# A two-layer interaction tower with an MLP: x loaded for two chunks at a time, picks in other banks, another last layer

## The edit

`LOADS` now has chunks 4 and 5 as one entry, so that GpSimd gathers all of chunk 5 and four columns of chunk 6 before it loads `x` for both. The matmuls that pick `x` of chunks 2 and 3 write other banks, ScalarE takes the picks of a chunk one step earlier in its program, and VectorE adds chunk 0's layer 1 after chunk 2's layer 0 products. In the last chunk layer 1 is contracted in whole matmuls of 128 rows into one bank, and ScalarE applies the relu straight from it. The output of the first 492 samples is weighted by VectorE and summed by one matmul with ones; for the last 20 samples the second MLP layer is turned round (samples on the partitions, bias by a matmul of one row), VectorE forms relu, weight and sum in one instruction, and a 32x32 transpose puts the sums in a row. The output is stored in two parts.

```diff
-JOINT = 6
-LOADS = [(PICKED,), (PICKED + 1,)] + [(c, c + 1) for c in range(JOINT, CH - 1, 2)] + [(CH - 1,)]
+LOADS = [(c, c + 1) for c in range(PICKED, CH - 1, 2)] + [(CH - 1,)]
...
-        x_ps = [acc1[1] + spare + acc1[0][:1], acc0 + acc1[1] + spare[:1], spare[::-1] + acc1[1] + spare[1:],
-                spare + acc1[0] + spare[:1]]
+        x_ps = [acc1[1] + spare + acc1[0][:1], acc0 + acc1[1] + spare[:1], acc0 + spare + acc1[1][:1],
+                acc0 + spare + acc0[:1]]
...
         def pair_at(c):
-            return WIDTHS[c - 1] if c % 2 else 0
+            return NC if c % 2 else 0
...
@@ gpsimd: load @@
-                if first // 2 >= XS:
-                    pool.wait_ge(prod_ready, unit1((first // 2 - XS) * 2 + 1, U1 - 1) + 1)
+                if LOADS[n][-1] >= 2 * XS:
+                    pool.wait_ge(prod_ready, unit1(LOADS[n][-1] - 2 * XS, U1 - 1) + 1)
...
-            for c in range(1, PICKED + 1):
+            for c in range(1, PICKED + 2):
                 gather(c, 0, GATHERS[c])
-            gather(PICKED + 1, 0, AHEAD)
+            gather(PICKED + 2, 0, AHEAD)
...
@@ tensor: contract1, mlp_y, pick, the loop @@
-                    for half in halves(squares):
-                        ins = nc.tensor.matmul(acc1[c % 2][half][:, 0:WIDTHS[c]], w1_sb[half_of(half), t, :],
-                                               prod[half_of(half), u % RING, n, 0:WIDTHS[c]],
+                    for half in halves(squares) if c < CH - 1 else (0,):
+                        rows = half_of(half) if c < CH - 1 else slice(0, P)
+                        ins = nc.tensor.matmul(acc1[c % 2][half][:, 0:WIDTHS[c]], w1_sb[rows, t, :],
+                                               prod[rows, u % RING, n, 0:WIDTHS[c]],
...
-                for m in range(M2):
-                    pe.wait_ge(h2_ready, part * M2 + m + 1)
-                    ins = nc.tensor.matmul(y_ps[0:1, lo:hi], wt3_sb[:, m:m + 1], h2_sb[:, m, lo:hi],
-                                           start=(m == 0), stop=(m == M2 - 1))
-                ins.then_inc(y_mm, 1)
+                pe.wait_ge(rows_set, 2)
+                pe.wait_ge(weighted_ready, 1)
+                nc.tensor.matmul(y_ps[0:1, 0:LATE], ones[:, :], weighted[:, 1, :],
+                                 start=True, stop=True).then_inc(y_mm, 1)
...
-                    if c >= 2 and a == POS - 1:
+                    if c == 3 and a == POS - 1:
                         pe.wait_ge(x_ready[c], 1)
...
                 if c == 2:
-                    pe.wait_ge(cur1_added, 1)
+                    pe.wait_ge(h_added, 3)
                     pick(3)
-                    pe.wait_ge(x_ready[3], 4)
...
+                            if c == 1:
+                                pe.wait_ge(h_added, 2)
                             pick(c + 1)
+                        if c < 3:
                             pe.wait_ge(x_ready[c + 1], POS)
...
-                            mlp_y(0)
+                            mlp_y()
+                            pe.wait_ge(rows_set, 4)
+                            pe.wait_ge(h2_ready, M2)
+                            nc.tensor.matmul(late_ps[0:LAST, 0:H2], one_row[:, :], b2_row_sb[:, :],
+                                             start=True, stop=False)
...
             mlp_h1(1, 1)
-            pe.wait_ge(h2_ready, M2)
-            pe.wait_ge(y_ready, 1)
-            mlp_h2(1)
-            mlp_y(1)
+            for k in range(M1):
+                pe.wait_ge(h1_ready, M1 + k + 1)
+                ins = nc.tensor.matmul(late_ps[0:LAST, 0:H2], h1_sb[:, k, LATE:], wt2_sb[:, k, :],
+                                       start=False, stop=(k == M1 - 1))
+            ins.then_inc(late_mm, 1)
...
@@ scalar: take_cur1, the loop @@
+                if c == CH - 1:
+                    nc.scalar.activation(cur1[:, c % 2, 0:WIDTHS[c]], acc1[c % 2][0][:, 0:WIDTHS[c]], ACT.Relu
+                                         ).then_inc(cur1_ready, 1)
+                    return
...
             take_x(0)
             take_h(0)
+            take_x(1)
             for c in range(CH):
                 if c + 1 < CH:
-                    if c + 1 < PICKED:
-                        take_x(c + 1)
                     take_h(c + 1)
+                    if c < 2:
+                        take_x(c + 2)
...
@@ vector: add_behind, the loop, the end @@
-                for n in range(PICKED - 2, CH - 1):
+                for n in range(1, CH - 1):
                     if unit1(n, U1 - 1) + RING - 1 == u:
                         add_cur1(n)
...
                         add_behind(unit0(c + 1, U0))
+                        if c == 1:
+                            add_cur1(0)
...
-                if c < PICKED - 2 or c == CH - 1:
-                    add_cur1(c)
+            dve.wait_ge(h2_ready, M2)
+            nc.vector.tensor_scalar(weighted[:, 0, :], h2_sb[:, 0, 0:LATE], wt3_sb[:, 0:1], None,
+                                    ALU.mult).then_inc(first_weighted, 1)
+            dve.wait_ge(first_weighted, 1)
+            nc.vector.scalar_tensor_tensor(weighted[:, 1, :], h2_sb[:, 1, 0:LATE], wt3_sb[:, 1:2],
+                                           weighted[:, 0, :], ALU.mult, ALU.add).then_inc(weighted_ready, 1)
             sum_cur1(CH - 1)
+            dve.wait_ge(late_mm, 1)
+            nc.vector.scalar_tensor_tensor(late_sb[:, :], late_ps[0:LAST, 0:H2], 0.0, wt3_row_sb[:, :],
+                                           ALU.max, ALU.mult, accum_out=y_column[0:LAST, 0:1]
+                                           ).then_inc(late_done, 1)
+            dve.wait_ge(late_done, 1)
+            nc.vector.transpose(y_row[:, :], y_column[:, :]).then_inc(late_turned, 1)
```

More of the change, by code:

```diff
@@ L84, with tower @@
 COLS = [(0, LATE), (LATE, B)]
+LAST = SIZES[-1]
+SQ = 32
 H1_AT, H2_AT, Y_AT, H1_DIRECT_AT = 4, 6, 8, 9
-def tower(nc, ids, table_starts, x_index, x_row, h_row, row_key, dense_t, table, w0a, w0b, w1, wt1, b1, wt2, b2, wt3, out):
+def tower(nc, ids, table_starts, x_index, x_row, h_row, row_key, dense_t, table, w0a, w0b, w1, wt1, b1, wt2, b2, wt3, b2_row, wt3_row, out):
     with ExitStack() as ctx:
@@ L131, in tower @@
         h2_sb = sb("h2_sb", [P, M2, B])
-        y_sb = sb("y_sb", [1, B])
+        y_sb = sb("y_sb", [1, LATE])
+        ones = sb("ones", [P, 1])
+        weighted = sb("weighted", [P, M2, LATE])
+        one_row = sb("one_row", [P, LAST])
+        b2_row_sb = sb("b2_row_sb", [P, H2])
+        wt3_row_sb = sb("wt3_row_sb", [LAST, H2])
+        late_sb = sb("late_sb", [LAST, H2])
+        y_column = sb("y_column", [SQ, SQ])
+        y_row = sb("y_row", [SQ, SQ])
         acc0 = [bank(f"acc0_{half}") for half in range(2)]
@@ L138, in tower @@
         h2_ps = acc0
-        y_ps = acc0[0]
+        late_ps = acc0[0]
+        y_ps = acc1[(CH - 1) % 2][1]
         warm_ps = acc1[0][1]
         h0_ps = acc1[1] + spare
-        x_ps = [acc1[1] + spare + acc1[0][:1], acc0 + acc1[1] + spare[:1], spare[::-1] + acc1[1] + spare[1:],
-                spare + acc1[0] + spare[:1]]
+        x_ps = [acc1[1] + spare + acc1[0][:1], acc0 + acc1[1] + spare[:1], acc0 + spare + acc1[1][:1],
+                acc0 + spare + acc0[:1]]
         ids_in = sem("ids_in")
@@ L179, in tower @@
         y_ready = sem("y_ready")
+        first_weighted = sem("first_weighted")
+        weighted_ready = sem("weighted_ready")
+        rows_set = sem("rows_set")
+        late_mm = sem("late_mm")
+        late_done = sem("late_done")
+        late_turned = sem("late_turned")
         stored = sem("stored")
@@ L226, in tower @@
         H_IN = 16 * 2
-        MLP_IN = 8 * 16
+        MLP_IN = 10 * 16
         @block.sync
@@ L247, in _ @@
             sp.dma_start(b2_sb[:, :], b2).then_inc(mlp_in, 16)
+            sp.wait_ge(rows_set, 1)
+            sp.dma_start(b2_row_sb[0:1, :], b2_row).then_inc(mlp_in, 16)
+            sp.dma_start(wt3_row_sb[:, :], wt3_row.broadcast_to([LAST, H2])).then_inc(mlp_in, 16)
             for c in range(PICKED, CH):
@@ L260, in _ @@
                     ).then_inc(x_stored[c % ES], 16)
-            sp.wait_ge(y_ready, len(COLS))
-            sp.dma_start(out, y_sb[:, :]).then_inc(stored, 16)
-            sp.wait_ge(stored, 16)
+            sp.wait_ge(y_ready, 1)
+            sp.dma_start(out[:, 0:LATE], y_sb[:, :]).then_inc(stored, 16)
+            sp.wait_ge(late_turned, 1)
+            sp.dma_start(out[:, LATE:], y_row[0:1, 0:LAST]).then_inc(stored, 16)
+            sp.wait_ge(stored, 32)
         @block.gpsimd
@@ L359, in mlp_h1, with mlp_h2 @@
                         ins.then_inc(h1_mm, 1)
-            def mlp_h2(part):
-                lo, hi = COLS[part]
+            def mlp_h2():
+                lo, hi = COLS[0]
                 for k in range(M1):
-                    pe.wait_ge(h1_ready, part * M1 + k + 1)
+                    pe.wait_ge(h1_ready, k + 1)
                     for m in range(M2):
@@ L369, in mlp_h2, with mlp_y @@
                             ins.then_inc(h2_mm, 1)
```

(34 more changed lines are left out.)

## The program it belongs to

```python
def _L0_rec_ref(hash_x, W0, W1):                       # hash_x: [512, 39, 16]
    x0 = hash_x
    B, F0, D = x0.shape
    L = W0.shape[1]                                    # 128
    z0 = jnp.einsum('bid,bjd->bdij', x0, x0).reshape(B, D, F0 * F0)
    cur0 = jax.nn.relu(jnp.einsum('bdk,kl->bld', z0, W0))
    next_h, direct0 = jnp.split(cur0, 2, axis=1)
    Fk = next_h.shape[1]                               # 64
    z1 = jnp.einsum('bid,bjd->bdij', x0, next_h).reshape(B, D, F0 * Fk)
    cur1 = jax.nn.relu(jnp.einsum('bdk,kl->bld', z1, W1))
    result = jnp.concatenate([direct0, cur1], axis=1)
    return jnp.sum(result, axis=-1)                    # [512, 192]
e = jnp.stack([tbl_0[ids[:, 0]], ..., tbl_38[ids[:, 38]]], axis=1)
z = _L0_rec_ref(e, L0_rec_W0, L0_rec_W1)
h = jnp.concatenate([z, dense_ctx], axis=1)            # [512, 208]
h = jnp.maximum(h @ W_top1 + b_top1, 0.0)              # [512, 512]
h = jnp.maximum(h @ W_top2 + b_top2, 0.0)              # [512, 256]
y = h @ W_top3                                         # [512, 1]
```

## Baseline

| | |
|---|---|
| time of the profiled execution / its span | 438.47 us / 436.6 us |
| PE busy | 421.3 us (96%) |
| DVE busy | 303.1 us (69%) |
| POOL busy | 261.9 us (60%) |
| ACT busy | 59.0 us (14%) |
| gathers, L275 POOL `e<-table,rows_sb` | x163, mean 1304 ns |
| loads, L288 POOL `x<-x_rows,index_sb` | x40, mean 1210 ns |
| PE waits for DVE, L325 `<- DVE prod L537` | 7.5 us in 2 waits, longest 6.2 us |
| mean granted TensorE clock | 0.987 |

### One profiled run, no edit

The page is one execution under the profiler, slowest core; times in us unless marked ns, Lnnn a source line. Parts: engine busy times, 40 slices in busy tenths (PEclk is TensorE's granted clock), DMA queues, the critical chain, the costliest instruction groups (busy, mean ns, idle before and its releaser), DMA issues.

```text
span 436.6 us, 5046 instructions
## 1 busy us (share of the span) xinstructions
PE 421.3 (96%) x2024; PEld 227.0 (52%) x2024; DVE 303.1 (69%) x314; ACT 59.0 (14%) x107; POOL 261.9 (60%) x209
## 2 busy tenths in 40 slices
PE   8899899999999599999999999999999999999997
PEld 3686656545655244444444444444444444466545
DVE  3337494879698188769878787978787878786300
ACT  1222211111110010101111111111111101011212
POOL 5777787886887688788888887888660051000000
PEclk9999999999999979999999999999999999999998
DMA  4720542453516525182528143822484151512000
GB/s 134 203 45 7 96 69 44 120 93 112 106 30 107 191 65 101 45 255 64 94 72 270 29 68 82 256 60 38 98 239 81 14 124 39 94 12 49 0 2 0
DMA packets 24269, 39.40 MB, mean 90 GB/s; under 512 B 6409, under 2 KB 13237, under 8 KB 24118
## 3 DMA queue, kind: packets, MB, share of 16 engines
q10 hardware_dynamic: 9648, 17.19, 20.5%
q0 software_dynamic: 9856, 17.90, 14.4%
q1 hardware_dynamic: 4742, 3.99, 3.3%
HBM read 21.86 MB, written 1.01 MB: 52 GB/s over the span
## 4 chain that ended last, share of the span: by engine, by line
PE 64%; POOL 4%; issue 2%; DMA 1%; DVE 1%; ACT 0%; DVEq 0%
PE acc L344 45%; PE acc L325 13%; POOL e L275 4%; PE acc L366 2%; DMA x<-x_rows,index_sb 1%; PE acc L331 1%; PE spare L356 1%; PE acc L356 1%; PE acc L375 0%; POOL x L288 0%; DVE prod L537 0%; DVE cur L570 0%; DVE zin_b L592 0%; ACT cur L483 0%; ACT cur L480 0%
## 5 line engine op out<-in xcount | busy, mean ns | idle before, releaser
L344 PE MATMUL acc<-prod,w_sb 64*128 64x512 f32 (+3 forms) x1360 | 286.7, 565 | 0.4 <-DVE prod L558 0.4
L275 POOL DMA_INDIRECT e<-table,rows_sb x163 | 212.6, 1304 | 49.6 <-issue 49.1
L558 DVE TENSOR_TENSOR prod<-x,h 128x1024 f32<-128x1024 f32 (+3 forms) x170 | 192.6, 1159 | 58.3 <-PE acc L344 22.1
L344 PEld LDWEIGHTS acc<-prod,w_sb 64*128 64x128 f32 x1360 | 149.1, 187 | 131.3 <-issue 127.6
L325 PE MATMUL acc<-prod,w_sum 64*128 64x512 f32 (+3 forms) x408 | 93.4, 580 | 8.3 <-DVE prod L537 7.5
L288 POOL DMA_INDIRECT x<-x_rows,index_sb x40 | 48.4, 1210 | 47.1 <-DVE prod L558 28.3
L537 DVE TENSOR_TENSOR prod<-x 128x1024 f32<-128x1024 f32 (+3 forms) x51 | 57.3, 1158 | 23.2 <-ACT x L502 12.8
L325 PEld LDWEIGHTS acc<-prod,w_sum 64*128 64x128 f32 x408 | 45.7, 192 | 49.6 <-issue 46.2
L570 DVE TENSOR_TENSOR cur<-acc,cur 128x512 f32<-128x512 f32 (+3 forms) x17 | 11.2, 658 | 32.7 <-ACT cur L480 32.7
L480 ACT ACTIVATE cur<-acc 128x512 f32<-128x512 f32 (+3 forms) x17 | 9.7, 572 | 176.3 <-PE acc L344 171.3
L456 ACT ACTIVATE h_direct<-acc 128x512 f32<-128x512 f32 (+3 forms) x17 | 9.7, 572 | 114.2 <-PE acc L331 114.2
(11 more groups left out here) (39 smaller groups left out, 79.3 us busy)
## 6 DMA issues: line engine op xcount, KB each, us to landing
h<-h_direct ACTq DMA_DIRECT2D x48, 256.0 KB, 6.1
h<-h_direct ACTq DMA_DIRECT2D x12, 240.0 KB, 5.8
e<-table,rows_sb POOLq DMA_INDIRECT x163
w_sb<-w SPq DMA_DIRECT2D x1, 1280.0 KB, 9.3
x_rows<-e SPq DMA_DIRECT2D x36, 24.4 KB
x<-x_rows,index_sb POOLq DMA_INDIRECT x40, 4.3
h<-h_direct ACTq DMA_DIRECT2D x4, 160.0 KB, 3.8
wt_sb<-wt SPq DMA_DIRECT2D x1, 512.0 KB
```

The costliest lines, as they stand in the source:

```text
L275: pool.indirect_dma_start(out=e[:, c % ES, k * D:(k + 1) * D], out_offset=None, in_=table, in_offset=bass.IndirectOffsetOnAxis(ap=rows_sb[ ...
L344: ins = nc.tensor.matmul(acc1[c % 2][half][:, 0:WIDTHS[c]], w1_sb[half_of(half), t, :], prod[half_of(half), u % RING, n, 0:WIDTHS[c]], sta ...
L558: nc.vector.tensor_tensor(prod[:, u % RING, :, 0:WIDTHS[c]], x_at(c)[:, a, :].unsqueeze(1).broadcast_to([P, 2, WIDTHS[c]]), h[:, c % 2, 2 ...
```

## A guess before measuring

The prediction took TensorE, busy 96% of the span, to bound the kernel. Its sum was 438.5 - 5.7 (wait) - 2.7 (clock) - 1.8 (picks) - 2.0 (last chunk and tail) = 426.3, stated as 426.5 us, range 423.5 to 431.5 us.

## On the chip

New time over old: 0.9763, so faster.

The changed kernel takes 427.93 us (median of 4 runs, 427.25 to 429.4), the kernel before on the same chip 438.76 us: a ratio of 0.9763, 95% interval 0.9742 to 0.9784. That is 10.8 us less by the medians and 10.4 us by the ratio. The profiled execution took 427.25 us with a span of 425.0 us, 11.6 us less than the span before. TensorE is now busy 98% of it.

What follows compares the result with a forecast made beforehand.

Steps and rivals of the forecast that it cites:

- 5.7 us of wait and 2.7 us of clock: Ahead of layer 0 of chunk 6: nearly all of TensorE's 6.24 us wait goes, and the half-speed clock behind it.
- 7.5 us off GpSimd's path: Ahead of the load of chunks 6 and 7: five load instructions fewer, about 1.5 us each with their gap.
- 10.0 us behind the start of a load: Chunks 4 and 6: TensorE can start layer 0 10.0 us after the load of x begins.
- the forecast 136: GpSimd would begin the load of chunks 6 and 7 at about 136 us instead of 143.94.
- the 146 forecast: Layer 0 of chunk 6: TensorE could start at 146 us, 10.0 us after its load begins.
- it just fits: Chunk 4: its load moves from 74.5 to about 91 us; layer 0 could start at 101, against 103.67 less 1.8.
- The picks, 1.8 us: Chunk 2: picks no longer wait for a copy (0.53 us) or behind chunk 0's layer 1 on ScalarE (1.29 us).
- The last chunk and the tail, 2.0 us: Kernel's end: 0.4 us in the last chunk, 1.0 us for copy and add, second MLP layer from 2.83 to 2.2 us.

## Looking back

### Why the prediction was right, and which of its terms were off

**The main cause.** The gain comes from loading x of chunks 4 and 5 with one set of five indirect DMAs instead of two. That alone took 8.9 of 10.4 us by the ratios, 8.2 of 10.8 by the medians (429.88 us against 438.11), and the changed kernel without it took 435.45 us. GpSimd issues gathers and loads back to back up to the load of chunks 6 and 7. With the ten instructions of two single loads ahead of it that load began at 143.94 us, with five at 131.67, and TensorE's wait of 6.24 us ahead of layer 0 of chunk 6 went to nothing. As TensorE no longer stood still, its granted clock did not fall from 1.00 to 0.50 behind the wait, and the same matmuls took 5.34 us instead of 8.04. The prediction had this mechanism and put 5.7 us of wait and 2.7 us of clock on it; between the start of layer 0 of chunk 5 and the end of that of chunk 6 the traces have 9.1 us. Against this stand 1.9 us that were lost just before (see the price, below).

**Where the load began, and when its data were there.** The prediction took 7.5 us off GpSimd's path, five times a mean issue, and expected the load of chunks 6 and 7 at 136 us. It began at 131.67 in place of 143.94: in that stretch the five instructions had cost 9.45 us, and 2.41 us went as well in which GpSimd had most likely stood waiting for the stores of chunk 7. With chunks 4 and 5 loaded one after the other, back to back and behind the same gathers as in the changed kernel, that load began at 142.93 us and the kernel took 435.44 us. So it is the number of instructions ahead of that load that counts, not their order; what the wait for stores adds comes back with them.

The prediction also took it that TensorE can start 10.0 us behind the start of a load. Here it was not so. The load began 4.3 us before the forecast 136, and its data took about 4 us longer than reckoned; that the two errors nearly cancelled was luck. VectorE's first product of chunk 6, in the kernel before:

```profile
152.53 1.23 DVE L537 TENSOR_TENSOR prod<-x 128x1024 f32<-128x1024 f32 x1 [9.76 <-DMA x<-x_rows,index_sb]
```

and in the changed kernel:

```profile
145.66 1.23 DVE L574 TENSOR_TENSOR prod<-x 128x1024 f32<-128x1024 f32 x1 [0.70 <-DMA x<-x_rows,index_sb]
```

It stood 8.6 us behind the start of the load and now stands 14.0 us behind it: the load begins 12.3 us earlier, its data are used only 6.9 us earlier. The five load instructions took 10.1 us (median) from issue to landing in place of 5.6; the spreading of `h`, issued from 133.56 to 138.98 us, is now in flight beside them, though no run shows that this is the cause. With 1.4 us from that product to TensorE's start, as before, TensorE could have started near 147.0 us (an estimate), for the 146 forecast. It came at 148.00, so the margin is about 1 us. With the old last chunk and tail the load began at 132.74 us, and TensorE did wait 1.27 us ahead of chunk 6.

**The price, "it just fits".** The price of the joint load is that chunk 4's x is loaded behind ten more gathers; the prediction had it come just in time. This step failed, by little. Chunk 4's load was expected at 91 us with TensorE 10.0 us behind it, as measured on the load of chunks 6 and 7. It began at 92.75, and TensorE started 12.15 us later, with a new wait of 1.67 us; laid side by side, the two timelines of TensorE put the loss at 1.94 us. With two loads of single width in the same place (92.55 us) there was no wait at all, and none with the joint load alone, which began at 89.45 us. The wait thus needs both the later start and the double width. The five load instructions took 6.9 to 8.2 us from issue to landing at double width and 3.9 to 5.5 at single width: the third load instruction, issued at 95.53 us in the changed kernel, took 7.80 us to land, and its single-width counterpart, issued at 95.33 us, had let VectorE start by 100.16 us. Behind this wait the granted clock stayed at 1.00.

**The picks, 1.8 us.** This is the earlier picking of x for chunk 2. The term was read off the two waits ahead of chunk 2, and TensorE did start there 1.40 us earlier. But the sum added it to the rest, and it did not add. With the single loads in place it went into the wait ahead of chunk 6, which grew from 6.24 to 7.67 us. With the joint load and the old tail, the new picks left layer 0 of chunk 6 where it was (148.91 against 148.82 us, and the second is from an execution that was 1.0 us late from the start) and the kernel took 431.09 us against 429.88 with the old ones; with the new tail they were worth 1.1 us (427.26 against 428.35 us). One reason is that TensorE, coming early, meets a load whose time GpSimd sets. Another is that GpSimd came to the load of chunks 4 and 5 about 3 us later with the new picks (92.57 against 89.45 us with the old tail, 93.14 against 90.26 with the new one). In the kernel before, its issues between 49 and 58 us were these (timeline of POOL):

```profile
49.16 0.94 POOL L275 DMA_INDIRECT e<-table,rows_sb  x1 [0.30 <-issue]
50.40 1.90 POOL L275 DMA_INDIRECT e<-table,rows_sb  x1 [0.30 <-issue]
52.60 1.83 POOL L275 DMA_INDIRECT e<-table,rows_sb  x1 [0.30 <-issue]
```

and in the changed kernel, whose VectorE starts chunk 2's products at 48.92 us in place of 50.32:

```profile
49.14 1.76 POOL L299 DMA_INDIRECT e<-table,rows_sb  x1 [0.30 <-issue]
51.21 1.83 POOL L299 DMA_INDIRECT e<-table,rows_sb  x1 [0.31 <-issue]
53.35 2.76 POOL L299 DMA_INDIRECT e<-table,rows_sb  x1 [0.30 <-issue]
```

GpSimd's next issue begins at 56.41 us in place of 54.74, so 1.7 of the 3 us arise here. Over the whole trace of the kernel before, the 32 issues beside which VectorE did nothing took 0.93 to 1.09 us, the 171 others 0.93 to 2.56 with a median of 1.36. Busy DMA engines are not the reason: their share in the last of these issues, from 53.3 to 56.2 us, was 0.03. The Trainium skill ("SBUF — State Buffer", section "Who interferes with whom") says that a VectorE instruction with two inputs in SBUF contends with a GpSimd instruction that reads SBUF, because its second input comes through a read interface that the two share. The trace agrees as far as it goes: VectorE was forming products of two SBUF inputs during all of the issue of 1.76 us and most of that of 2.76. The same section infers that such products don't hold up the writing of DMA descriptors; if an indirect DMA's issue is counted as that, these rows speak against it. That the shared interface is the cause was not tested by a run of its own.

**The last chunk and the tail, 2.0 us.** Measured: 2.95 us with the two timelines laid side by side, and with the old last chunk and tail put back the kernel took 431.09 us in place of 427.93, 3.2 us more (2.7 by the ratios). The direction and the parts were right, the sizes too small. Inside the last chunk 1.05 us came instead of 0.4: the outputs by one matmul and the bias row saved the 0.4 us that was counted, and the stretches of layer 1 that now run as whole matmuls of 128 rows 0.36 us; the rest lies in stretches whose instructions did not change. Behind it 1.90 us came instead of 1.6: the second layer took 1.90 us, not 2.2. The granted clock stayed at 1.00, where the old tail, with its eight short matmuls, had 0.65 in that window; how much of the difference is the clock's, no run separates.

**The sum.** 426.3 us was forecast by terms, 427.93 us came. The wait and the clock gave 9.1 us for 8.4, the last chunk and the tail 2.95 for 2.0; the wait ahead of chunk 4 took 1.9 us that was not in the sum, and of the picks' 1.8 us at most 1.1 reached the end. These errors have opposite signs: that the time came within 1.6 us of the sum is owed in part to that.

### What to carry to other kernels

When one engine issues transfers back to back, the data that arrive late are paid for by every instruction ahead of them, so count the issues up to the late one: with two sets of five merged, a late load began 12.3 us earlier and the kernel took 8 to 9 us less. Reckon from when the data land, not from when the transfer begins: those 12.3 us brought the data 6.9 us earlier. The load of double width also handed over its first part later, so look at who needs that first part. Terms that lie ahead of a wait on another engine must not be added to terms behind it, because a lead up to that wait is mostly spent in it.

### What the runs showed of the hardware

- An indirect DMA of GpSimd took 0.93 to 1.09 us to issue while VectorE was idle; beside VectorE's work it took 1.36 us in the median (kernel before) and up to 3.70 (changed kernel, at 150.06 us). Where VectorE's products of chunk 2 were moved to an earlier time, a load later on began 3 us later.
- TensorE waits of 6.24, 7.00 and 7.67 us were each followed by about 5 us of work at a granted clock of 0.50. Behind waits of 1.2 to 1.8 us the clock stayed at 1.00. A wait of 6.24 us so cost 8.9 us: the wait and 2.7 us in which the same matmuls took 8.04 us instead of 5.37.
- The width of an indirect load counted for when its data were there. Issued at the same place, the third load instruction of chunk 4 took 7.80 us from issue to landing at double width, and at most 4.8 us (95.33 to 100.16) at single width; the double-width load that began 3.3 us earlier made nobody wait. The chain of waits of the changed kernel has it between GpSimd and VectorE (start us, us, what):

```profile
95.53 7.80 DMA x<-x_rows,index_sb
...
103.53 1.24 DVE prod L574
```
